# A graph network on one core: when TensorE takes the scores by row, and the order of the last two batches

**Profiler page.** One profiled execution on the slowest core, in us unless ns is written; L12 is line 12 of the kernel. 1 busy time (PEld: TensorE's weight loads), 2 busy tenths in 40 slices (PEclk: granted clock), 3 DMA queues, 4 the chain that ended last, 5 costly groups with the idle time before them and its releaser, 6 DMA issues. The chain is left out here.

```text
span 530.0 us, 9162 instructions
## 1 busy us (share of the span) xinstructions
PE 369.2 (70%) x2522; PEld 269.1 (51%) x2522; DVE 366.6 (69%) x1433; ACT 225.5 (43%) x721; POOL 333.3 (63%) x359
## 2 busy tenths in 40 slices
PE   0939577688888889894759444287676777666763
PEld 0824134245656465674759444165555555554552
DVE  6995984579688869698877764356565565665653
ACT  0652040304243343546243143456565565555652
POOL 6954435441777774777777601477777777777771
PEclk9977677677988888995757677557778777888778
DMA  7964999998999998912222200121222222222221
GB/s 283 424 269 150 377 402 334 355 339 349 384 369 398 415 396 351 340 41 69 64 53 64 51 31 30 45 57 50 61 60 61 67 60 66 67 73 72 68 72 42
DMA packets 27860, 96.20 MB, mean 181 GB/s; under 512 B 6624, under 2 KB 13152, under 8 KB 19616
## 3 DMA queue, kind: packets, MB, share of 16 engines
q1 hardware_dynamic: 15360, 71.51, 33.9%
q0 software_dynamic: 9344, 19.75, 15.5%
q10 hardware_dynamic: 3104, 4.33, 2.2%
HBM read 89.14 MB, written 6.42 MB: 180 GB/s over the span
## 5 line engine op out<-in xcount | busy, mean ns | idle before, releaser
L687 POOL DMA_INDIRECT G<-wh_table,idx x146 | 152.4, 1044 | 103.4 <-DVE idx L1190 61.1
L1377 POOL DMA_INDIRECT G<-h_table,idx x146 | 138.3, 947 | 49.1 <-issue 38.4
L1463 DVE TENSOR_TENSOR_SCAN S<-Fl,S,psf 128x128 f32<-128x128 f32 x107 | 51.3, 479 | 66.3 <-PE psf L1422 58.2
L1422 PE MATMUL psf<-identf,G 128*128 128x128 f32 x146 | 57.0, 390 | 53.9 <-DMA G<-h_table,idx 53.1
L831 PE MATMUL psf<-adjf,packw 128*128 128x512 f16 x256 | 79.2, 454 | 20.4 <-DMA adjf<-in_adj_dram 16.5
L1437 PE MATMUL psf<-Sb,OL 128*128 128x128 f32 x292 | 74.6, 348 | 0.2 <-DVE rows_out L1487 0.2
L1401 ACT COPY Sb<-psf 128x128 f32<-128x128 f32 x146 | 38.9, 266 | 73.8 <-PE psf L1428 73.3
L1422 PEld LDWEIGHTS psf<-identf,G 128*128 128x128 f32 x146 | 24.7, 169 | 84.8 <-DMA G<-h_table,idx 82.3
L1437 PEld LDWEIGHTS psf<-Sb,OL 128*128 128x128 f32 x292 | 60.6, 257 | 0.4 <-ACT Sb L1401 0.4
L1387 ACT ACTIVATE dg<-identb,keep 128x128 bf16<-128x128 bf16 x146 | 58.9, 404 | 2.6 <-PEq L470 2.6
L831 PEld LDWEIGHTS psf<-adjf,packw 128*128 128x128 f16 x256 | 25.8, 111 | 60.8 <-issue 21.5
(11 more groups left out here) (161 smaller groups left out, 646.3 us busy)
## 6 DMA issues: line engine op xcount, KB each, us to landing
adjf<-in_adj_dram SPq DMA_DIRECT2D x64, 1024.0 KB, 14.0
G<-wh_table,idx POOLq DMA_INDIRECT x146
G<-h_table,idx POOLq DMA_INDIRECT x146, 2.6
out_dram<-rows_out SPq DMA_DIRECT2D x32, 64.0 KB
wh_table<-OQ ACTq DMA_DIRECT2D x7, 272.0 KB, 7.2
h_table<-h1b ACTq DMA_DIRECT2D x3, 384.0 KB
xsf<-in_x_dram SPq DMA_DIRECT2D x2, 512.0 KB, 9.7
xsf<-in_x_dram SPq DMA_DIRECT2D x2, 256.0 KB, 4.4
```

What stands on the lines that cost most here:

```text
L687: pool.indirect_dma_start(G[:, plan.at[k] + b, :], None, wh_table, bass.IndirectOffsetOnAxis(ap=idx[:, n:n + 1], axis=0)).then_inc(gathere ...
L1377: pool.indirect_dma_start(G1[:, n % NG, :], None, h1_table, bass.IndirectOffsetOnAxis(ap=idx[:, n:n + 1], axis=0)).then_inc(found[n % NG], 16)
L1422: nc.tensor.transpose(ps[:, 1 + m % 2, 0:P], G1[:, m % NG, :], ident[:, :]).then_inc(tr_done, 1)
L1463: V.tensor_tensor_scan(S[:, n % 5, :], Fl[:, n % 3, :], ps[:, 1 + n % 2, 0:P], start, ALU.mult, ALU.max).then_inc(scan_done, 1)
```

**Starting point.**

| | us |
|---|---|
| median of three runs | 528.4 (527.38 to 528.83) |
| the profiled execution, its own time | 531.6 |
| its span, from the first to the last instruction | 530.0 |
| busy: PE / DVE / POOL / ACT | 369.2 / 366.6 / 333.3 / 225.5 |
| first gather of the second stage begins | 336.74 |
| mean granted TensorE clock | 0.772 of full speed |

**Reference program.**

```python
h = jnp.maximum(_layernorm(x, axis=-1), 0.0)
# graph attention (L0)
Wh = (h @ W).reshape(N, H, D)
e = s_src[:, None, :] + s_dst[None, :, :]        # s_src, s_dst: Wh times a
e = jnp.where(e >= 0, e, ALPHA * e)
e = jnp.where(adj[:, :, None] > 0, e, NEG_INF)
attention = jax.nn.softmax(e, axis=1)
x = x + jax.nn.elu(jnp.einsum('ijh,jhd->ihd', attention, Wh).reshape(N, H * D))
h = jnp.maximum(_layernorm(x, axis=-1), 0.0)
# maximum over the neighbours (L1)
x = x + jnp.where(has_nbr[:, None], max over j with adj[i, j] != 0 of h[j], 0)
```

**Modification.** There are four edits, all in `edge_attention`.

1. TensorE, turns 0 to 9: `pack_to` of point 2 goes behind `scores_by_row(k-1)`, so that both packings of points 2 and 3 follow it.
2. TensorE, turn 10: `aggregate(8)` is cut in two. Three of its six tiles come first, then `scores_by_row(9)`, then the other three.
3. VectorE, turns 11 and 12: the order becomes `maxima(9)`, `finish(8)`, `less_max(9)`, `weigh(9)`, `finish_rest(8)`, and then `finish(9)`, `finish_rest(9)`.
4. ScalarE: `h1_out(8)` moves from turn 11 to the end, behind `elus(9)` of turn 12. `h1_out(9)` writes its rows into `E2` in place of `h1b` and so no longer waits for the store before it; `scores_by_row(9)` has read `E2` by then.

No instruction is added or removed.

```diff
@@ ScalarE, h1_out
-                    if f >= 2:
-                        act.wait_ge(h1_stored, 16 * (f - 1))
+                    if f == NBT - 1:
+                        act.wait_ge(rowe_done, NBT)
+                        rows_h = E2[:, 0:len(tl) * D].rearrange("p (t d) -> p t d", d=D)
+                    else:
+                        rows_h = h1b[:, 0:len(tl), :]
+                        if f >= 2:
+                            act.wait_ge(h1_stored, 16 * (f - 1))
...
@@ ScalarE, loop
                 sum_words_to(words_done(k, 2))
-                h1_out(k - 3)
+                if k <= NBT:
+                    h1_out(k - 3)
                 sum_words_to(words_done(k, 3))
+            h1_out(NBT - 2)
+            h1_out(NBT - 1)
             act.wait_ge(h1_stored, 16 * (NBT - 1))
@@ TensorE
-            def aggregate(k):
+            def aggregate(k, part=slice(None)):
                 tl = plan.tiles(k)
-                for t in tl:
+                for t in tl[part]:
...
                 pack_to(words_free(k, 1))
-                aggregate(k - 2)
-                pack_to(words_free(k, 2))
-                if 0 <= k - 1 < NBT:
+                if k == NBT:
+                    aggregate(k - 2, slice(0, 3))
                     scores_by_row(k - 1)
+                    aggregate(k - 2, slice(3, None))
+                else:
+                    aggregate(k - 2)
+                    if 0 <= k - 1 < NBT:
+                        scores_by_row(k - 1)
                 pack_to(words_free(k, 3))
@@ VectorE, loop
                 together(*when(new, extract, k))
+                if k > NBT:
+                    together(*when(k - 2 < NBT, maxima, k - 2))
+                    together(finish(k - 3))
+                    together(*when(k - 2 < NBT, less_max, k - 2))
+                    together(*when(k - 2 < NBT, weigh, k - 2))
+                    together(finish_rest(k - 3))
+                    continue
```

More of the change, by code:

```diff
@@ L786, in h1_out @@
                     act.wait_ge(rstd1_ready, f)
-                    if f >= 2:
-                        act.wait_ge(h1_stored, 16 * (f - 1))
+                    if f == NBT - 1:
[5 more added lines that the diff above has]
+                            act.wait_ge(h1_stored, 16 * (f - 1))
                     for j, t in enumerate(tl):
-                        nc.scalar.activation(h1b[:, j, :], xs[:, t, :], ACT.Relu, bias=bias[:, t:t + 1],
+                        nc.scalar.activation(rows_h[:, j, :], xs[:, t, :], ACT.Relu, bias=bias[:, t:t + 1],
                                              scale=rstd[:, t:t + 1]).then_inc(h1_ready, 1)
@@ L793, in h1_out @@
                     (_, rows), = tile_rows(h1_table, tl[0], tl[-1] + 1)
-                    act.dma_start(rows, h1b[:, 0:len(tl), :]).then_inc(h1_stored, 16)
+                    act.dma_start(rows, rows_h).then_inc(h1_stored, 16)
             sum_words_to(words_done(-1, POINTS - 1))
```

**Effect.** Faster: a run takes 1.4% less time than it did.

The changed kernel takes 521.2 us (median of five runs, 516.24 to 523.66) against 528.83 us of the kernel before in the same session (median of five, 527.38 to 531.06). The ratio is 0.9856, interval 0.9814 to 0.9898: faster by 1.4%, 7.6 us in the medians. The forecast was 523.0. Medians take in every execution, while the ratios and their intervals leave out the executions in a slower state, so a ratio and its two medians need not agree exactly.

A forecast was written before the change was run, and what follows sets the result against it. No engine is full throughout: GpSimd's gathers bound the untouched second stage, and TensorE's queue, then a chain of engines, the first. Front 2.1 plus tail 3.3 is 5.4 us, so 528.4 - 5.4 = 523.0 us, range 519.0 to 526.6.

The forecast's parts named there:

- the wait for `E2`: Turn 4, TensorE: VectorE writes `E2` until 157.38, TensorE would be there at 156.5; packing stands behind it half a us.
- The loss to the stream ahead of turn 5: TensorE's half tile of `adj` comes at the DMA's pace, so of 1.8 us gained in front only 0.4 survives.
- the sum: Whole kernel: front 2.1 us plus tail 3.3 us, 5.4 us in all.
- the landing of `adj`: Turns 1 and 2, TensorE: packing waits for `adj` to land, so edit 1 gives 0.4 us for both together.
- GpSimd takes part of it back: Batch 7's gathers: `idx` comes 2.3 us earlier, but GpSimd is free only in time to start them 2.1 us earlier.
- ScalarE late next: Tail: `h1_out(7)` ends at 313.6, diagonals and exponentials at 315.9, so `weigh(9)` begins 1.6 us earlier; without `h1_out(7)` 3 us.
- So it keeps its length: Tail, TensorE: `aggregate(9)` again follows over 4 us idle at 1.2 GHz, so its duration stays unchanged.
- The stream as the bound: `adj` part: the stream of `adj` sets the pace, edit 1 gives nothing, tail alone 525.1 us; chance 0.19.
- The slower rival: Turns 1 to 6: later packing starves the `adj` stream, up to 14.4 us lost, up to 539.5 us; chance 0.07.
- 9 us of reserve: Loads of `adj`: some 9 us usually queued ahead, so delaying two loads by 2.4 us was costed at nothing.
- The fourth rival: Tail: ScalarE holds `exponentials(9)`, VectorE's wait moves there with `finish_rest(8)` behind it; only the front stays, 526.3 us; chance 0.09.
- The faster rival: Front 4 us, as all TensorE's waits count, tail 5 us, as the clock rises; about 519.5 us; chance 0.15.

The follow-up runs named there:

- second profile before: Nothing changed: a copy of the kernel before was run and profiled once more; 528.62 us, ratio 0.9971 to the kernel before.
- experiment 2: Edit 1 alone, turns 1 to 6, tail as before, against the kernel before: 525.35 us, ratio 0.9923.
- experiments 8 and 9: Changed kernel with `h1_out(7)` moved to turn 11 on ScalarE, behind `sums_out(9)` (522.75 us) or straight behind the exponentials of batch 9 (520.45 us).
- experiment 3: Edits 2 to 4 alone, TensorE's old packing place put back in the changed kernel: 526.57 us, ratio 0.9970 to the kernel before.
- second session: The unchanged copies of both kernels run once more: changed kernel 523.0 us, ratio 0.9866; copy of the kernel before 528.62 us.

**Why the prediction was right or wrong.**

**Right: TensorE's queue is what edit 1 is worth, not VectorE's wait.** VectorE's wait for the scores went from 10.8 us to 0.3, and turns 3 to 6 gained 3.1 us, near the 0.96 that TensorE had waited in each. Turn by turn (means of the old order against the new) turn 3 gained 1.1, turn 4 lost 0.5, turn 5 gained 1.1 and turn 6 gained 1.4. The forecast had 0.96, 0.46, then a loss of 1.4 to the stream with 0.96 on top, and 0.96: 1.9 in all. That turn 4 brings little was forecast, with the wait for `E2` as its reason (1.5 us in the first profile after, 0.5 in the second). The loss to the stream ahead of turn 5 did not come, and that is 1.2 us of what the sum lacks.

**Wrong in size: turns 1 and 2.** The forecast took 0.4 us for both and they gained 2.6. It came from turn 2 (26.6 us against 24.1); turn 1 gained nothing. The step that failed is the one that let the landing of `adj` set the pace there, so that whatever stands ahead of the packing is free. In the second profile before, that turn's packing waited for `adj` (0.23 and 0.97 us) and the scores behind it took 3.98 us, in part at the lower clock; in the changed kernel's first profile they took 2.95 in front of the waits. What was moved is hidden under the wait, and it seems to keep the clock up as well. The part of the clock is only read from these durations; no run isolates it.

**Half shown: GpSimd takes part of it back.** GpSimd's first gathers of batches 6, 7 and 8 in the changed kernel, beside the earlier trace rows:

```profile
193.87 1.02 POOL L687 DMA_INDIRECT G<-wh_table,idx  x1 [3.96 <-DVE idx L1203]
219.58 1.02 POOL L687 DMA_INDIRECT G<-wh_table,idx  x1 [0.50 <-issue]
246.18 1.03 POOL L687 DMA_INDIRECT G<-wh_table,idx  x1 [0.80 <-issue]
```

The gathers of batch 7 wait for no `idx` any more: the idle time before them is 0.50 us in all six profiles with the new order in turns 3 to 6, and 0.50 to 1.53 with the old one (1.53 in the first profile before). So they can start at most 1.0 us earlier behind batch 6, as the forecast's step says. How much is lost behind that is not shown. The stretch to `aggregate(8)` grew from 80.6 to 81.5 us in the means, where the forecast had 0.2 us, but the two ranges overlap, and in the two profiles with the new order in turns 3 to 6 and the old tail it did not grow (80.1 and 81.4, beside 79.6 to 81.4 with the old order and without the new tail). The front in all: 4.8 us by the cuts and 4.1 by experiment 2, against 2.1 in the sum and 4 as its high end. The sum lacked 2.2 us in turns 1 and 2 and 1.2 in turns 3 to 6, and was 0.7 too good behind them.

**Right in its order of events, too large: the tail.** The steps came as written: the scores ahead of the last three tiles, ScalarE late next with `h1_out(7)`, 1.76 us of waiting, `finish_rest(8)` hidden, the wait of 1.71 gone. The sum was 3.3 us; the stretch fell from 37.35 to 34.4 between the two first profiles, and by 2.4 us from the mean of the old tails. Two things make the difference. The forecast counted from the slowest old tail of all (37.4; the others reach down to 35.8). And one step failed: "So it keeps its length". The third tile and the last matmul of `aggregate(9)` before, to be laid beside the earlier trace rows:

```profile
321.80 1.01 PE L948 MATMUL psf<-G,OQ 128*128 128x132 f32 x6
323.55 0.39 PE L952 MATMUL psf<-mwh,dnone 128*128 128x132 f32 x2
```

and the same of the changed kernel, with the first tile ahead of them:

```profile
304.08 1.69 PE L957 MATMUL psf<-G,OQ 128*128 128x132 f32 x6 [5.53 <-DVE G L1265]
307.76 1.52 PE L957 MATMUL psf<-G,OQ 128*128 128x132 f32 x6
310.03 0.39 PE L961 MATMUL psf<-mwh,dnone 128*128 128x132 f32 x2
```

TensorE comes to `aggregate(9)` after 5.53 us of idle time where it had 4.90, and the third tile still runs at 1.2 GHz (1.52 us, granted clock 0.50 from 306 to 309 us) where it took 1.01 before. In the three profiles with the new tail `aggregate(9)` takes 6.2 to 6.3 us, in the six with the old one 5.3 to 5.8 (mean 5.6). In experiments 8 and 9, with 4.17 us of idle time, it takes 5.2 and 5.5. So in means the tail is 1.4 us from edits 2 and 3 (1.6 in the sum) and 1.7 from edit 4 (1.7 in the sum), less 0.7 that the clock takes back (nothing in the sum). That the longer idle time is what keeps the clock down is read from these profiles; no run changes it alone. The spread of the old tails is TensorE's clock too: the stretch between the two aggregations takes 17.7 to 18.7 us, of which `aggregate(8)` itself takes 7.4 to 8.4 and the rest 10.3 each time.

**The rivals.** The stream as the bound, with edit 1 worth nothing, is out by experiment 2, though only its strict form of 0 us. So is the Trainium skill's limit of about 358 GB/s ("DMA: Bandwidth & Descriptors", Specifications) as a limit here: the changed kernel moves 397 GB/s over the same 66 us, and 410 and 412 in the windows beside. The slower rival was rightly bounded by the queue of loads: with six buffers the median landing was 14.0 us and the swap gained, with four it is 7.7 to 9.0 and the swap costs some 6 us. The forecast's 9 us of reserve is not 9 us of freedom, though: the loss of one tile of buffers used up the gain. The fourth rival, with the wait of VectorE moved to ScalarE and nothing gained in the tail, is out by experiment 3: the wait is there (1.76 us), but the tail is 2.4 us shorter. The faster rival (519.5) is not far from what was measured. Its front of 4 us was nearer than the forecast's 2.1; its tail of 5 was wrong, and for the opposite reason, since the clock stayed down longer.

One reading of edit 1 stays untested. In the first profile before, the two holes of the stream, 6 us at a share of 0.72 and 6 us at 0.80, are worth some 2.9 us of loads (0.28 x 6 + 0.20 x 6, an estimate), about as much as the 3.1 us that turns 3 to 6 gained. TensorE's waits for the word sums go and the hole at 198 us fills together in all five profiles of the new order, and no run parts the two.

So the total fell within the range (5.4 us forecast, 7.6 measured in the first session, 7.1 by the ratio of the second), and its two terms were off in opposite directions, the front by 2.7 us too little and the tail by 0.9 too much. That they partly cancel is luck, and so is that the second session's median is exactly the 523.0 that was forecast.

**What to carry to other kernels.**

A wait that an engine in front of the queue removes is worth what the engine with the full queue gains by it, not what the waiter stops waiting: here 10.8 us of VectorE's waiting stood for about 3 us. Moving work ahead of a buffer's release is safe only while transfers are queued behind it; the same edit gave 4 us with three tiles of buffers and cost some 6, in the medians, with two. And an order that leaves TensorE idle for longer ahead of its last work can give back part of its gain to the clock: here 0.7 of 3.1 us. Where executions spread by 1%, compare stretches cut at the same instructions over several profiles before crediting an edit with what one pair of profiles shows.

**What the runs showed of the hardware.**

The stream of `adj` moves at quite different rates with the DMA share near 1.0. Between 84 and 102 us the twelve profiles with six buffers have shares of 0.94 to 1.01 and rates of 324 to 416 GB/s; in the four of them with a share of 0.99 or more the rate is 359, 364, 385 and 416. The share counts the time that packets took, so a share of 1.0 does not say that the stream is at its best. What sets the rate was not found.

TensorE comes out of an idle time at the lower clock for longer in some cases than in others: the same `aggregate(9)` took 5.2 to 5.5 us behind 4.17 us of idle time, 5.3 to 5.8 behind 4.90 and 6.2 to 6.3 behind 5.53.

In the profiles the rate of the stream and the clock level at which TensorE comes out of a wait move a stretch by 1 to 4 us with no edit at all, and most times of one kernel lie within 3 us of their median, single ones up to 7 us from it.
